# Routing the last layer's experts inside its attention loop instead of behind it

## The chip, the cores and the metric

The kernel runs on one core of one Trainium2 chip. The metric is the device time of one execution in microseconds; three runs of the kernel before gave 2447.2, 2453.79 and 2461.28 us, median 2453.79. The engines are PE (TensorE, matrix products), DVE (VectorE), ACT (ScalarE), POOL (GpSimd) and SP (SyncE, which only issues DMAs here). Each runs its own list of instructions; they wait for one another on semaphores.

## The reference

4096 tokens (64 sequences of 64) of width 256 pass through a token embedding and two layers. Each layer is an attention and a mixture of experts. The part that the change touches is the second half of the last block:

```
xn = rms(hidden, g1); q, k, v with 4-bit grouped weights, k and v quantised; causal attention, 8 heads
h      = hidden_states + o @ qgroup(w_o).T
hn     = rms(h, g2).reshape(T, D)
logits = hn @ w_gate.T
tv, ti = top_k(softmax(logits), 2);  tv = tv / sum(tv)          # two of eight experts per token
for e in range(8):
    up  = silu(hn @ qgroup(w1[e]).T) * (hn @ qgroup(w3[e]).T)
    moe = moe + rw[:, e:e+1] * (up @ qgroup(w2[e]).T)
return h + moe
```

## The kernel before, in words

The tokens lie as 32 tiles of 128 rows (TILES), 8 chunks of 4 tiles (CHUNKS, U). The phases follow one another, each closed by a barrier of all engines (`end_phase`): attention of the first layer; its experts together with the next attention (`ffn0_attn1`), which also unpacks and quantises the last layer's expert weights into DRAM; the last attention (`block1_weights`, `block1`); `route`; `experts`; `combine`.

`block1` is a software pipeline written out by hand. Every engine runs `step(t)` for t from -3 to 34, and in it handles several tiles at different stages: g = t+3 and f = t+2 (norm, projection, quantisation of keys and values, rotation), n = t+1 (transposes, scores), t itself (softmax, value product), b = t-1 (output projection, residual, second norm, `hn` rows) and c = t-2 (transposed high and low halves of hn, gate logits). The order of the `if` blocks in a step is the order on the engine. On POOL a step is: normalise the probabilities (L2330), add to h (L2336), the power for the norm (L2338), rotate queries (L2319, L2323), scale and rotate keys (L2348, L2319, L2323), and copy the hn rows to a buffer for all tiles (L2355). On DVE the main ones are L2489, L2494, L2499 (add the rotated halves, waits for POOL), L2503, L2441 to L2460 (extremes and scales), L2509, L2516, L2469, L2471, L2521 (hn rows), L2525, L2476, L2532 (logits out of PSUM). Behind the loop DVE picks the top two of all 32 tiles at once (`TopTwo.select`, L1257 to L1278) and copies gates and masks.

`route` loads two constants, stores the 4 MB residual h to DRAM (L2681), ranks each token within its expert by two matmuls against a triangle and ones (L2690), and computes on DVE a row number for each of the 8192 token and expert pairs, packed so that each expert begins at a multiple of 256 rows (L2707 to L2741). POOL then scatters the hn rows with 64 indirect DMAs (L2748) into `expert_rows_in`, which `ffn0_attn1` has filled with zeros by 39 DMAs from SP (L1547), each group of them behind a wait for a tile of that attention. `experts` runs 39 tiles of 256 rows in order; ACT loads tile n from row 256 n (L2842), PE and DVE read from a table which expert's weights the tile takes. `combine` loads h back, gathers both expert results of each row with 64 indirect DMAs on POOL (L3058), and DVE adds them (L3070).

The first layer already routes in another manner (`Places`, L1075 to L1204): each expert has its own region of CAP = 4352 rows; per chunk of four tiles the counts are carried on (`counted`), five small matmuls give the ranks (`tensor`), nine DVE operations give row numbers and shares (`vector`), and the rows are scattered as soon as their chunk is placed. At the end `tables` computes in 31 operations the first free row of each expert (for clearing the 256 rows behind it), the expert and the place of each of the 39 tiles, and packed row numbers for the results.

## Time and profile before

| | |
|---|---|
| median of three runs | 2453.79 us |
| profiled execution, its own time | 2457.56 us |
| its span in the profile | 2455.8 us |
| PE busy | 1730.5 us, 70% |
| DVE busy | 1500.7 us, 61% |
| POOL busy | 1384.6 us, 56% |
| ACT busy | 1262.7 us, 51% |

The profile shows one execution. Busy time is the sum of the instructions on an engine; the span is what all of them lie in. Lines such as L2499 are lines of the kernel before. Read from the stages' first and last instructions: last attention loop from 1187 to 1708 us, selection and routing to 1821, experts to 2364, combine to 2456.

### The profile page before, as it was taken

To read this page: it belongs to the slowest core of one execution; us is meant where nothing else is said; L and a number is where in the kernel's file an instruction comes from. 1 tells how busy PE (TensorE), PEld (TensorE's weight loads), DVE (VectorE), ACT (ScalarE), POOL (GpSimd) and SP (SyncE) were. 2 spreads that over 40 slices of the span, in tenths; PEclk is the share of its full clock that TensorE was granted. 3 is DMA by queue.
4 is the path that set the end of the run, shared out by engine and by line. 5 is a ranking of instruction groups with operands and counts; after the bars stand their busy time and mean duration, and the time that the engine had idled before them with its cause. 6 is when DMAs were issued, how large, how long until landed. Compare 5 with 4: busy or idle time off the path is not lost. (4 is left out here: it accounts for less than half of the span.)

```text
span 2455.8 us, 51052 instructions
## 1 busy us (share of the span) xinstructions
PE 1730.5 (70%) x16952; PEld 1326.0 (54%) x16953; DVE 1500.7 (61%) x3140; ACT 1262.7 (51%) x3131; POOL 1384.6 (56%) x1546
## 2 busy tenths in 40 slices
PE   3889985546547727783488888886019999999940
PEld 1567674334436615562266666664018888888830
DVE  3677764888876667768588888885103333333323
ACT  2667663467646747763366666664014444444420
POOL 5556455476754578840477888874643333333356
PEclk9899997767768969996699999998559999999975
DMA  4666552413446542312000000000346111111134
GB/s 122 179 172 176 157 140 58 168 62 119 168 143 211 184 141 86 126 64 81 7 1 1 1 1 1 1 1 1 151 151 259 38 38 38 38 43 34 38 140 147
DMA packets 150402, 226.43 MB, mean 92 GB/s; under 512 B 78288, under 2 KB 105168, under 8 KB 143696
## 3 DMA queue, kind: packets, MB, share of 16 engines
q1 hardware_dynamic: 125168, 165.87, 21.0%
q0 software_dynamic: 13824, 37.77, 4.8%
q10 hardware_dynamic: 11232, 20.45, 2.5%
q8 instruction: 107, 1.75, 0.3%
q14 instruction: 71, 0.58, 0.1%
HBM read 114.15 MB, written 109.90 MB: 91 GB/s over the span
## 5 line engine op out<-in xcount | busy, mean ns | idle before, releaser
L2829 POOL TENSOR_TENSOR ex_ul<-ex_u,ex_uh 128x256 f16<-128x256 f32 x273 | 183.3, 672 | 365.7 <-ACT ex_uh L2868 365.7
L2918 DVE SCALAR_TENSOR_TENSOR ex_u<-ex_silu,ex_scales,bank 128x256 f32<-128x256 f32 x273 | 131.0, 480 | 232.9 <-ACT ex_silu L2863 172.5
L2868 ACT CAST ex_uh<-ex_u 128x256 f16<-128x256 f32 x273 | 110.4, 405 | 204.3 <-DVE ex_u L2918 192.9
L988 POOL TENSOR_SCALAR ew_stage<-ew_stage,ew_lowest,ew_highest 128x128 f32<-128x128 f32 x216 | 187.0, 875 | 45.0 <-ACT ew_stage L980 34.1
L219 PE MATMUL bank<-ex_weights,ex_uh 128*128 x546 | 149.0, 273 | 23.9 <-POOL ex_ul L2829 23.8
L2863 ACT ACTIVATE ex_silu<-bank,ex_scales 128x256 f32<-128x256 f32 x273 | 129.3, 474 | 67.8 <-PE bank L221 65.6
L2982 PE MATMUL bank<-ex_xh,ex_weights 128*128 128x256 f16 x546 | 149.7, 274 | 8.5 <-SPq L2819 6.2
L2319 POOL TENSOR_TENSOR b_sin_part<-b_qkv,b_cos_sin 128x128 f32<-128x128 f32 (+1 forms) x128 | 134.7, 1073 | 27.9 <-ACT b_qkv L2378 25.4
L2983 PE MATMUL bank<-ex_xl,ex_weights 128*128 128x256 f16 x546 | 149.4, 274 | 0.0
L219 PE MATMUL bank<-ex_xh,ex_weights 128*128 128x256 f16 x546 | 149.4, 274 | 0.0
L220 PE MATMUL bank<-ex_xl,ex_weights 128*128 128x256 f16 x546 | 149.4, 274 | 0.0
L221 PE MATMUL bank<-ex_xh,ex_weights 128*128 128x256 f16 x546 | 149.3, 274 | 0.0
L220 PE MATMUL bank<-ex_weights,ex_uh 128*128 x546 | 149.0, 273 | 0.0
L221 PE MATMUL bank<-ex_weights,ex_ul 128*128 x546 | 148.8, 273 | 0.0
L1015 PE MATMUL bank<-ident,ew_stage 128*128 128x128 f32 x336 | 65.7, 333 | 112.6 <-DVE ew_stage L1004 84.4
L980 ACT ACTIVATE ew_stage<-ew_stage,ew_round,ew_inv_scale 128x128 f32<-128x128 f32 x336 | 138.0, 484 | 5.9 <-DVE ew_inv_scale L961 5.9
L436 POOL TENSOR_TENSOR a_s<-a_s,a_max 128x1024 f32<-128x1024 f32 x32 | 66.3, 2073 | 123.2 <-DVE a_max L568 123.2
L2368 ACT ACTIVATE b_s<-bank,b_minus_max 128x128 f32<-128x128 f32 x256 | 92.3, 393 | 80.1 <-DVE b_minus_max L2476 80.1
L480 ACT COPY a_qr<-bank 128x512 f32<-128x512 f32 x128 | 79.7, 723 | 91.1 <-PE bank L667 91.1
L1015 PEld LDWEIGHTS bank<-ident,ew_stage 128*128 128x128 f32 x336 | 48.5, 172 | 123.6 <-issue 86.6
L2902 DVE TENSOR_TENSOR ex_xl<-bank,ex_xh 128x512 f16<-128x512 f32 x39 | 27.0, 692 | 127.0 <-ACT ex_xh L2854 127.0
L2323 POOL TENSOR_TENSOR b_qkv<-b_qkv,b_cos_sin 128x1024 f32<-128x1024 f32 x64 | 101.5, 1585 | 5.0
(444 smaller groups left out, 6320.7 us busy)
## 6 DMA issues: line engine op xcount, KB each, us to landing
qr<-a_qr SPq DMA_DIRECT2D x32, 1024.0 KB, 4.8
ew_stage<-in_L_ffn_w SPq DMA_DIRECT2D x24, 896.0 KB, 6.2
wx<-ew_turned SPq DMA_DIRECT2D x8, 2240.0 KB, 10.0
ex_weights<-wx SPq DMA_DIRECT2D x8, 2240.0 KB, 8.9
a_srel<-qr SPq DMA_DIRECT2D x64, 256.0 KB, 4.7
f_xn<-routed_rows SPq DMA_DIRECT2D x39, 256.0 KB, 2.9
expert_rows_out<-f_silu_and_u SPq DMA_DIRECT2D x39, 256.0 KB, 2.3
expert_rows_in<-f_zero_rows SPq DMA_DIRECT2D x39, 256.0 KB
```

The costliest lines, as they stand in the source:

```text
L219: nc.tensor.matmul(out, a[0], b[0], start=start, stop=False)
L220: nc.tensor.matmul(out, a[0], b[1], start=False, stop=False)
L221: return nc.tensor.matmul(out, a[1], b[0], start=False, stop=stop)
L980: self.core.nc.scalar.activation(x, x, ACT.Identity, bias=self.magic[:, :], scale=self.col(self.inv, j)[:, g:g + 1])\
L988: self.core.nc.gpsimd.tensor_scalar(x, x, self.col(self.lo, j)[:, g:g + 1], self.col(self.hi, j)[:, g:g + 1], ALU.max, ALU.min).then_inc(s ...
L1015: last = self.core.nc.tensor.transpose(bk.tile(job)[:, n * P:(n + 1) * P], self.st[:, j % self.SLOTS, g, :], self.core.ident[:, :])
L2319: nc.gpsimd.tensor_tensor(sin[:, :, f, :], src[:, :, 1 - f, :], rot[:, 1, f * 64:(f + 1) * 64].unsqueeze(1).to_broadcast([P, n, 64]), ALU. ...
L2829: nc.gpsimd.tensor_tensor(ul[:, j % SL, :], uu[:, j % SL, :], uh[:, j % SL, :], ALU.subtract)\
L2863: nc.scalar.activation(sil[:, j % SL, :], bk.tile(("p", j))[:, 0:MT], ACT.Silu, scale=sc[:, j // FB, j % FB:j % FB + 1])\
L2918: nc.vector.scalar_tensor_tensor(uu[:, j % SL, :], sil[:, j % SL, :], sc[:, j // FB, FB + j % FB:FB + j % FB + 1], bk.tile(("p", j))[:, MT ...
L2982: nc.tensor.matmul(sums, wq, xh[:, i, kd, :], start=True, stop=False)
L2983: nc.tensor.matmul(sums, wq, xl[:, i, kd, :], start=False, stop=False)
```

## The change

The last layer takes over the manner of the first. `select` is cut in two, `pick` (top two and mask) and `gate` (gate values). In `block1`, once the fourth tile of a chunk has its logits, DVE picks and counts at the end of that step; two steps later DVE makes the gates, places the chunk and writes the row numbers; PE does the five rank matmuls ahead of the gate matmuls of that step, in columns 256 to 511 of PSUM bank 7; ACT does the exponential in between; POOL scatters one tile (two indirect DMAs) at the end of each of its steps, eight tiles behind, straight from a buffer of hn rows that now holds 16 tiles, and no longer copies them. `route` is gone: behind the loop stand the last chunk's placement, the tables, the last scatters, and eight DMAs of SP that clear the rows behind each expert's last. The rows go to `routed_rows`, the same tensor as in the first layer. ACT in `experts` reads each tile's place from the table before it issues the load. The residual h stays in SBUF through the experts, so its store and load are gone, as are the 39 clearing DMAs in `ffn0_attn1`.

```diff
@@ ffn0_attn1, SP
                     if later_step(i)[1] == 0:
                         weights(later_step(i)[0])
-                    if live(i):
-                        full(sp, "ax", i)
-                        for t in range(clears, (i + 1) * MTILES // TILES):
-                            sp.dma_start(a["rows_in"][t * MT:(t + 1) * MT, :].rearrange("(p b) d -> p (b d)", b=2), zero[:, :])\
-                                .then_inc(cleared, 16)
-                        clears = (i + 1) * MTILES // TILES
...
-                sp.wait_ge(cleared, 16 * MTILES)
@@ block1, SP
                 sp.dma_start(g2[:, :], a["L1_ffn_g2"].partition_broadcast(P)).then_inc(loaded, 16)
+                pl.load(sp, a)
+                sp.wait_ge(zeroed, 1)
+                sp.wait_ge(pl.s_table, pl.FREE_AT)
+                for e in range(E1):
+                    r = sp.value_load(pl.first_free[0:1, e:e + 1], min_val=0, max_val=E1 * CAP - MT)
+                    sp.dma_start(a["rows0_in"][bass.ds(r, MT), :].rearrange("(p b) d -> p (b d)", b=2), zero[:, :]).then_inc(s_z, 16)
+                sp.wait_ge(s_z, 16 * E1)
@@ block1, POOL
+                pool.memset(zero[:, :], 0.0).then_inc(zeroed, 1)
                 pool.wait_ge(loaded, 5 * 16)
+                def scatter(k):
+                    q = k // U
+                    pool.wait_ge(pl.s_at.sem, pl.s_at.value(q, pl.SLOTS_AT - 1))
+                    for i in range(2):
+                        pool.indirect_dma_start(out=a["rows0_in"],
+                                                out_offset=bass.IndirectOffsetOnAxis(ap=slots[:, k, i:i + 1], axis=0),
+                                                in_=hr[:, k % HR, :], in_offset=None).then_inc(s_sc.sems[q % (HR // U)], 16)
...
-                    if b.real():
-                        after(pool, d_hn, b, None, core.pool_waits)
-                        nc.gpsimd.tensor_copy(b.of(hn), hr[:, b.k % U, :]).then_inc(d_kept.sem, 1)
+                    if 0 <= t.k - 8 < TILES:
+                        scatter(t.k - 8)
                 steps(pool, step, AHEAD, BEHIND)
+                for k in range(TILES + BEHIND - 8, TILES):
+                    scatter(k)
+                for q in range(CHUNKS - HR // U, CHUNKS):
+                    pool.wait_ge(s_sc.sems[q % (HR // U)], s_sc.value(q // (HR // U)))
@@ block1, ACT
+                    if t.k >= 6 and t.k % U == 2:
+                        top.scalar(act, t.k // U - 1)
                 steps(act, step, AHEAD, BEHIND)
-                top.scalar(act, 0)
@@ block1, DVE
+                pl.start(dve)
+                ranks.open(dve)
+                def placed(q):
+                    top.gate(dve, q)
+                    dve.wait_ge(top.s_g.sem, top.s_g.value(q, 0))
+                    pl.vector(dve, q, ranks, q, slots, share)
...
-                        nc.vector.scalar_tensor_tensor(hr[:, b.k % U, :], xk[:, b.k % U, :], r2[:, k4], g2[:, :], ALU.mult, ALU.mult)\
+                        q = b.k // U - HR // U
+                        if q >= 0:
+                            dve.wait_ge(s_sc.sems[q % (HR // U)], s_sc.value(q // (HR // U)))
+                        nc.vector.scalar_tensor_tensor(hr[:, b.k % HR, :], xk[:, b.k % U, :], r2[:, k4], g2[:, :], ALU.mult, ALU.mult)\
...
-                        nc.vector.tensor_scalar(c.of(top.lg)[:, 0:8], bank("g")[:, 0:8], 1 / WS, None, ALU.mult)\
+                        nc.vector.tensor_scalar(top.lg[:, c.k % U, 0:8], bank("g")[:, 0:8], 1 / WS, None, ALU.mult)\
                             .then_inc(drained["g"].sem, 1)
+                        if c.k % U == U - 1:
+                            after(dve, drained["g"], c)
+                            top.pick(dve, c.k // U)
+                            pl.counted(dve, c.k // U)
+                        if c.k >= U and c.k % U == 1:
+                            placed(c.k // U - 1)
                 steps(dve, step, AHEAD, BEHIND)
-                after(dve, drained["g"], Tile(None, TILES - 1))
-                top.select(dve, 0)
-                dve.wait_ge(top.s_g.sem, top.s_g.value(0, 0))
-                nc.vector.tensor_copy(gates[:, :, :], top.gates[:, :, :])
-                nc.vector.tensor_copy(masks[:, :, :], top.mask[:, :, :])
+                placed(CHUNKS - 1)
+                pl.tables(dve, ranks, CHUNKS)
@@ block1, PE
                         free("x", g)
+                        q = (c.k - 1) // U - 1
+                        if q >= 0 and (c.k - 1) % U == 1:
+                            pe.wait_ge(ranks.drained(q), ranks.n_out(0, q))
...
                         free("g", c)
+                        if c.k >= U and c.k % U == 1:
+                            pl.tensor(pe, c.k // U - 1, ranks, c.k // U - 1)
...
+                pl.tensor(pe, CHUNKS - 1, ranks, CHUNKS - 1)
+                pl.totals(pe, ranks, CHUNKS)
@@ route: the whole function is removed
@@ experts, ACT
                 def load(c, i):
-                    tile = act.snap(2 * c + i) if not isinstance(c, int) else 2 * c + i
+                    n = 2 * c + i
+                    tile = act.value_load(tile_at[0:1, n:n + 1] if isinstance(n, int) else tile_at[0:1, bass.ds(n, 1)],
+                                          min_val=0, max_val=E1 * CAPT - 1)
@@ combine
-        h = sb("cb_h", [P, TILES, D], F32)
+        h = core.h
...
-                sp.dma_start(h[:, :, :], a["h_rows"]).then_inc(loaded, 16)
...
-                dve.wait_ge(loaded, 16)
```

## Rows read from the trace of the kernel before

**Rows 1.** Windows: stretch, its length, busy us (instructions) by engine, granted clock, DMA share, GB/s.

```profile
1224.00:1666.00 442.00, 392.23 (x2668) 275.89 (x2667) 381.26 (x694) 295.86 (x991) 349.53 (x346) 1.00 0.00 1
1666.00:1708.00 42.00, 29.33 (x205) 22.28 (x202) 19.94 (x46) 19.40 (x67) 19.59 (x23) 0.89 0.00 1
1708.00:1821.00 113.00, 2.08 (x4) 1.18 (x4) 20.43 (x139) 0.42 (x1) 61.87 (x64) 0.50 0.30 114
```

**Rows 2.** Timelines (start, us, instruction, [idle before]): logits, first and last scatter, first load.

```profile
1707.61 0.17 DVE L2532 TENSOR_SCALAR b_logits<-bank 128x8 f32<-128x8 f32 x1 [0.42 <-PE bank L221]
...
1731.96 1.14 POOL L2748 DMA_INDIRECT expert_rows_in<-hn,slot  x1 [25.92 <-DVE slot L2731]
...
1812.08 0.96 POOL L2748 DMA_INDIRECT expert_rows_in<-hn,slot  x1 [0.30 <-issue]
...
1820.62 0.91 ACTq L2842 DMA_DIRECT2D ex_rows<-expert_rows_in  x2
```

**Rows 3.** Timeline of POOL in one steady step of the attention loop.

```profile
1480.52 0.40 POOL L2355 COPY hn<-b_hn_rows 128x256 f32<-128x256 f32 x1
1482.46 1.90 POOL L2330 TENSOR_TENSOR b_s<-b_s,b_rsum 128x1024 f32<-128x1024 f32 x1 [1.54 <-DVE b_rsum L2503]
...
1486.24 0.55 POOL L2338 TENSOR_TENSOR b_rms<-b_sum_squares_eps,minus_half 128x1 f32<-128x1 f32 x1 [1.19 <-DVE b_sum_squares_eps L2516]
...
1501.29 0.55 POOL L2338 TENSOR_TENSOR b_rms<-b_sum_squares_eps,minus_half 128x1 f32<-128x1 f32 x1 [1.19 <-DVE b_sum_squares_eps L2516]
```

**Rows 4.** Timeline of DVE: L2447 with POOL idle, then the same steady step.

```profile
1200.32 0.16 DVE L2447 TENSOR_TENSOR b1kv_scale<-b1kv_max,b1kv_min 128x4 f32<-128x4 f32 x1
...
1480.68 1.58 DVE L2499 TENSOR_TENSOR b_qkv<-b_qkv,b_sin_part 128x1280 f32<-128x1280 f32 x1 [0.38 <-POOL b_qkv L2323]
...
1483.77 0.60 DVE L2447 TENSOR_TENSOR b1kv_scale<-b1kv_max,b1kv_min 128x4 f32<-128x4 f32 x1
...
1491.97 0.17 DVE L2532 TENSOR_SCALAR b_logits<-bank 128x8 f32<-128x8 f32 x1
...
1493.74 1.29 DVE L2489 TENSOR_TENSOR b_ol<-bank,b_oh 128x512 f16<-128x512 f32 x2 [0.90 <-ACT b_oh L2387]
```

**Rows 5.** Timelines of DVE and PE in the first layer: pick, counts, placement, rank matmuls.

```profile
563.80 0.37 DVE L1257 MAX8 f_top<-f_logits 128x8 f32<-128x8 f32 x4
...
566.58 0.17 DVE L1097 TENSOR_TENSOR f_counts<-f_counts,f_chunk_counts 128x8 f32<-128x8 f32 x1
...
542.90 0.18 DVE L1125 TENSOR_TENSOR f_rank<-bank,f_expert_numbers 128x32 f32<-128x32 f32 x1
...
545.08 0.22 DVE L1137 TENSOR_REDUCE f_shares<-f_slot_gates 128x8 f32<-128x64 f32 x1
...
667.31 0.30 PE L1105 MATMUL bank<-f_two_mask,f_before 128*128 128x32 f32 x2
...
668.12 0.39 PE L1109 MATMUL bank<-f_counts,f_ones 128*128 128x32 f32 x2
```

**Rows 6.** Timelines of DVE and SP in the first layer: tables and clears.

```profile
693.67 0.16 DVE L1163 COPY f_tables<-bank 128x8 f32<-128x8 f32 x1
...
703.82 0.20 DVE L1203 CAST f_packed_slots<-f_slot_values 128x64 int32<-128x64 f32 x1
...
695.62 8.40 SPq L1509 DMA_DIRECT2D routed_rows<-f_zero_rows  x8
```

**Rows 7.** Timelines: a first gather between compute, a held scatter, and DVE beside it.

```profile
954.38 1.07 POOL L1607 DMA_INDIRECT f_silu_and_u<-expert_rows_out,f_packed_slots  x1 [0.16 <-issue]
...
551.16 2.00 POOL L1573 DMA_INDIRECT routed_rows<-f_xn,f_slots  x1 [0.20 <-issue]
...
550.11 2.08 DVE L1004 SCALAR_TENSOR_TENSOR ew_stage<-ew_stage,ew_scaled_by 128x896 f32<-128x896 f32 x2
```

**Rows 8.** Waits in experts and combine: who waited for whom, us in total, times, longest.

```profile
DVE ex_scales L2911 <- issue: 13.3, 37, 0.4
...
DVE cb_h L3070 <- DMA cb_h<-h_rows: 16.4, 1, 16.4
```

More of the change, by code:

```diff
@@ L1041, in low, with __init__, open, tile @@
             .then_inc(bk.drained(job), 1)
+class OneBank:
+    def __init__(self, core, name, out):
+        self.out, self.filled, self.emptied = out, core.sem(f"{name}_full"), core.sem(f"{name}_drained")
+    def open(self, dve):
+        dve.sem_inc(self.emptied, 1)
+    def tile(self, job):
+        return self.out
+    def full(self, job):
+        return self.filled
+    def drained(self, job):
+        return self.emptied
+    def n_full(self, c, job):
+        return job + 1
+    def n_free(self, c, job):
+        return job + 1
+    def n_out(self, c, job):
+        return job + 2
 CAP = TOKENS + MT
@@ L1254, in select, with pick @@
     def select(self, dve, c):
+        self.pick(dve, c)
+        self.gate(dve, c)
+    def pick(self, dve, c):
         nc, lg = self.core.nc, self.lg[:, :, 0:8]
@@ L1539, in _ @@
                     dma(sp, d_yo, t, YO)
-                clears = 0
                 for i in range(a_first, a_last):
@@ L2193, in steps, with block1 @@
         step(Tile(None, k))
-def block1(core, a, hn, gates, masks):
+def block1(core, a, slot, share, tile_expert, tile_at):
     nc = core.nc
@@ L2755, in experts @@
-def experts(core, a, tile_expert):
+def experts(core, a, tile_expert, tile_at):
     nc = core.nc
@@ L3100, in program @@
             if upto > 3:
[L3101 to L3104 removed]
+                block1(core, a, slot, share, tile_expert, tile_at)
             if upto < 5:
@@ L3107, in program @@
                 return
-            route(core, a, hn, gates, masks, slot, share, tile_expert)
-        experts(core, a, tile_expert)
-        combine(core, a, slot, share, out)
+            experts(core, a, tile_expert, tile_at)
+            combine(core, a, slot, share, out)
 def constants():
```

133 lines of the change are left out of this document (18 added, 115 removed).

## The prediction

> **What bounds the kernel now.** I first read the windows view, stage by stage [rows 1]. From 1224 to 1666 us the attention loop of the last layer keeps PE, DVE and POOL all busy (392, 381 and 350 of 442 us) at full granted clock. From 1708 to 1821 us there is a hole of 113 us in which PE works 2 us and POOL 62. The timelines of single engines say what fills it [rows 2]: the last logits leave PSUM at 1707.78, the first scatter starts at 1731.96, the 64th ends at 1813.04 (one each 1.27 us, on POOL alone), and the first load of the experts is issued at 1820.62. That is 112.8 us from logits to experts: 24.2 of selection and placement, 81.1 of scatters, 7.6 for landing and the change of phase. Nothing else runs but a 4 MB store beside them, so shortening it moves the end one for one.
>
> Then I read one steady step of the loop, POOL beside DVE [rows 3, 4]. A step takes 15.05 us (L2338 at 1486.24 and 1501.29), and the 27 from 1260 to 1667 us are alike. Its cycle: DVE from L2499 (1480.68) to L2516 without a pause, then POOL from L2338 (1486.24) to the end of its last L2323 (1480.58, so 1495.63 one step on), which releases L2499 again. POOL has 1.54 us idle before L2330 and 1.19 before L2338; its copy of hn lies in a hole. DVE has 0.90 idle before L2489 and 0.38 before L2499. So what POOL or DVE gets beyond these idles lengthens each step. A second thing is in the rows: L2447 on four elements takes 0.60 us here, and took 0.16 at 1200.32 with POOL idle. It ends where POOL's L2330 ends (1484.36). Such DVE instructions wait for POOL's running one.
>
> **The change, part by part.**
>
> Tail after the last logits. Anchor T0 = 1707.78. The same code exists in the first layer [rows 5]: picking, gates and counts for one chunk last 2.95 us (563.80 to 566.75), placement 2.40 (542.90 to 545.30); the slot numbers are the sixth of its nine operations, 1.35 us in. Five rank matmuls take 1.2 us on PE (667.31 to 668.51) and run beside the gates. Slots stand at T0 + 0.15 + 2.95 + 0.3 (waiting for the last rank matmul) + 1.35 = T0 + 4.8. Tiles up to 26 are scattered in the loop, tile 27 on leaving it, and 8 scatters are left: 10.1 us, T0 + 14.9. With the same 7.6 us behind them the experts start at T0 + 22.5. Beside this SP reads eight first free rows and clears behind them: tables start at T0 + 6.0, the clears 1.95 later (693.67 to 695.62), issue takes 8.40 and landing about 2, so T0 + 18.4; the tables themselves take 10.35 (693.67 to 704.02) and end at T0 + 16.4 [rows 6]. Both are inside 22.5, by some 1 to 4 us: if the clears end last it costs 1. Saved: 112.8 - 22.5 = **90.3 us**. The bounds of this term: 86 (clears and phase change in a row) to 92.
>
> Scatters in the loop. A pair behind compute costs POOL 0.16 + 1.07 + 0.30 + 0.96 = 2.49 us [rows 2, 7]. It stands where the hn copy stood, at 1480.58. If it goes first, L2330 starts 2.49 after it instead of 1.88: +0.6. But L2499 becomes ready in the same 0.1 us, and with it a first scatter can be held: at 551.16 one took 2.00 instead of 0.96 and ended 0.97 after the L1004 of DVE beside it [rows 7]. Held until 1482.2, the pair ends near 1484.4, L2330 is 2.0 late; L2447 and what follows it on DVE then run freely before L2330 instead of waiting behind it, the 1.19 us before L2338 vanish, and the step grows by 0.8. Both orders give nearly the same; I take 0.75. Full steps with a scatter in front and POOL's rotations behind are t = 8 to 29, 22 of them: **16.5 us**. Bounds: 0 (POOL's 12.1 us a step, less 0.4 of copy, plus 2.5, is still under 15.05) and 2.0 each, 44.
>
> The Trainium skill, "SBUF — State Buffer", section "Who interferes with whom", says that a tensor_tensor with two SBUF inputs does not keep GpSimd from making descriptors, while a copy or tensor_scalar in a two-port mode does. The 2.00 us row disagrees: L1004 is of the two-input kind. By the rule only the first order is left, +0.6 a step and 13 us in place of 16.5; its warning of a descriptor stall would strike where a tensor_scalar meets the pair, and none stands there.
>
> Placement in the loop. In PE's step the five rank matmuls stand ahead of the gate matmuls, whose result L2532 takes at 1491.97 with no slack: +1.0. Then DVE does gates (four operations of 0.22) and placement, 3.3 together, behind L2532, with L2484 and L2489 queued behind them and PE waiting for L2489. Stepped through POOL's instructions of that stretch (0.4 to 0.7 each), seven of the thirteen need the port, and I count 0.55 of waits. Against it: L2484 no longer waits (0.4), the idles 0.90 and 0.38, and 0.6 that the scatter costs anyway. 1.0 + 3.3 + 0.55 - 0.4 - 0.9 - 0.38 - 0.6 = 2.6 us, six times, and 1 for the seventh, in an emptying loop: **16.6 us**. Picking and counts, 2.1 us by the same rows (2.95 less the gates), with 0.5 of waits: 0.3, seven times: **2.1 us**. Bounds of both together: 0 (all in idles, which grow as POOL becomes the limit) to 45 (each operation waits 0.3 more). PE's new wait for the drained rank bank and DVE's for old scatters (four chunks back) are met a step earlier: 0. ScalarE's small exponential, 0.2, falls into its idles before L2368: 0.
>
> Start of the phase. Three more loads are issued by SP behind the five, each 0.4, and DVE waits for them before its first xn: **+1 us** (0 to 4). The zero fill on POOL lies in its idle start.
>
> First layer. The 39 clears and SP's wait for each tile go; no engine but SP waited for them, and the last wx store waited for DVE. 0 (gain up to 3).
>
> Experts. ScalarE reads the tile's number from SBUF before each load. DVE's like reads leave 0.36 us (13.3 over 37) [rows 8]; ScalarE's sequencer has that between its casts, and the loads are a pair ahead. 0; if it delays the chain, 39 x 0.36 = 14.
>
> Combine. DVE waited 16.4 us for h [rows 8]; POOL's 64 gathers are issued all the same, and the last one sets the end. 0. The 4 MB store and load of h hid beside scatters and gathers. 0.
>
> **Sum.** -90.3 + 16.5 + 16.6 + 2.1 + 1 = -54.1 us. The profiled execution took 2457.56 us with a span of 2455.8, and -54.1 gives 2403.5; it stands 3.8 above the median of the runs, 2453.79, so 2399.7: **2400 us**.
>
> **Rivals.**
> (a) The loop hides most of it: POOL's and DVE's idles take the pick and half of the placement; 13 + 5 + 1 = 19 lost, 2383 us. For it: the idles sum to 2.7 on POOL. Against: the cycle has none.
> (b) PE's clock: the placement step leaves PE waiting some 3.5 us for L2489. In the loop's end, where PE is busy for 29 of 42 us, the granted clock was 0.89 on average against 1.00 in the full loop [rows 1]. PE works 392/442 x 15.05 = 13.4 us in a step; if a fifth of that runs at the lower level (1.2 GHz instead of 2.4) it takes 2.6 us more, 6 times: 15, 2415 us.
> (c) The experts' chain pays the reads: 14 more, 2414 us.
> (d) The other side: the port changes hands with each instruction, and each small DVE operation of the chunk (19 that use two inputs or copy) waits for a whole POOL instruction, mean 349.5/346 = 1.01 us [rows 1]. 7 x 19 x 1.01 = 134, less 12 of idles, with 17.5 of the rest: 140 lost against 90 won, 2504 us. It turns slower from 0.64 us a wait. For it: L2447. Against: such operations took 0.2 each in the first layer beside POOL's work [rows 5].
> (e) It doesn't do what it says: scatters pile up and the hole stays, 24 of it gone at most. Against: a pair a step is 2.5 of 15 us. 2446 us or so.
>
> **How the numbers follow.** The forecast 0.55, (a) 0.13, (b) 0.13, (c) 0.07, (d) 0.07, (e) 0.02, the rest 0.03 near no change. The likeliest with its own error is 2387 to 2416. The range for 8 in 10 adds most of (a) to (c) and the upper bound of the loop's terms: 2374 to 2438. A change below 0.5% (12 us) can't be told from none: faster 0.90, same 0.04, slower 0.06.
>
> **What would show it.** The step from L2338 to the next: 15.05 before, 15.8 in plain steps with scatters, about 18.5 with placement, 16 with a pick. The mean of the steps t = 8 to 29 near 16.6. The distance from the last logits to the experts' first load: 22.5. The scatter in the loop at 0.96 to 2.0 us. The experts stage at 543 us and the combine at 92, unchanged. I am wrong if the step grows by over 3 us on average, if the hole is over 30 us, or if the clock in the loop is below 0.95.

## The result and the profile after

The changed kernel took 2431.18 us (median of 4 runs, 2425.06 to 2434.45) against 2456.07 for the kernel before on the same chip: a ratio of 0.9899, 95% interval 0.9863 to 0.9936. It is faster by 25 us, where 54 were forecast. The measured time lies inside the range given (2374 to 2438), but the likeliest case and its own band (2387 to 2416) missed it.

Windows of the changed kernel (columns as in [rows 1]): the loop from its first full step, its emptying, the hole, the experts.

```profile
1241.00:1700.00 459.00, 386.64 (x2569) 272.58 (x2568) 397.36 (x833) 279.01 (x934) 367.29 (x340) 0.97 0.03 13
1700.00:1759.00 59.00, 41.36 (x268) 29.74 (x266) 33.16 (x85) 24.84 (x89) 37.13 (x36) 0.87 0.05 21
1759.00:1786.00 27.00, 2.91 (x12) 2.71 (x12) 13.94 (x62) 0.23 (x1) 14.21 (x15) 0.50 0.39 151
1786.00:2337.00 551.00, 510.20 (x4524) 439.04 (x4524) 188.44 (x390) 255.85 (x586) 182.73 (x273) 0.99 0.20 70
```

The hole, the stretch from the last logits to the experts' first load, was 113 us [rows 1] and is 27 us long. The loop is longer, and its granted clock is 0.97 and no longer 1.00. Timelines of the changed kernel (start, us, instruction): last logits, first scatter of the last chunk, last scatter, first load of the experts.

```profile
1758.81 0.17 DVE L2597 TENSOR_SCALAR b_logits<-bank 128x8 f32<-128x8 f32 x1 [0.42 <-PE bank L221]
...
1767.10 0.96 POOL L2361 DMA_INDIRECT routed_rows<-b_hn_rows,b_slots  x1 [0.30 <-issue]
...
1776.52 0.96 POOL L2361 DMA_INDIRECT routed_rows<-b_hn_rows,b_slots  x1 [0.30 <-issue]
...
1786.51 1.47 ACTq L2803 DMA_DIRECT2D ex_rows<-routed_rows  x2
```

Against [rows 2], the same landmarks give this ledger. "Loop" is from the first xn on DVE (1193.37 before, 1191.37 after) to the end of the last drain of logits (1707.78, 1758.98); "experts" is from their first load to the last ex_y.

| stage | before | after | difference | forecast |
|---|---|---|---|---|
| up to the first xn | 1193.4 | 1191.4 | -2.0 | +1 |
| loop | 514.4 | 567.6 | +53.2 | +35.2 |
| last logits to first load | 112.8 | 27.5 | -85.3 | -90.3 |
| experts | 542.6 | 549.4 | +6.8 | 0 |
| the rest | | | -1.1 | 0 |
| span | 2455.8 | 2427.4 | -28.4 | -54.1 |

So the question is the loop's 18 us, then the experts' 7 and the hole's 5.

A step with a scatter pair, no pick and no placement, POOL and then DVE, in the changed kernel (it answers to [rows 3, 4]):

```profile
1360.92 2.38 POOL L2361 DMA_INDIRECT routed_rows<-b_hn_rows,b_slots  x1 [0.17 <-issue]
1363.60 0.97 POOL L2361 DMA_INDIRECT routed_rows<-b_hn_rows,b_slots  x1 [0.30 <-issue]
1364.59 1.91 POOL L2381 TENSOR_TENSOR b_s<-b_s,b_rsum 128x1024 f32<-128x1024 f32 x1
...
1367.96 0.57 POOL L2389 TENSOR_TENSOR b_rms<-b_sum_squares_eps,minus_half 128x1 f32<-128x1 f32 x1 [0.78 <-DVE b_sum_squares_eps L2578]
...
1360.85 1.49 DVE L2561 TENSOR_TENSOR b_qkv<-b_qkv,b_sin_part 128x1280 f32<-128x1280 f32 x1 [0.38 <-POOL b_qkv L2374]
...
1363.85 0.15 DVE L2509 TENSOR_TENSOR b1kv_scale<-b1kv_max,b1kv_min 128x4 f32<-128x4 f32 x1
1364.04 2.52 DVE L2511 TENSOR_SCALAR b1kv_scale<-b1kv_scale 128x4 f32<-128x4 f32 x1
```

The first scatter is held while DVE adds the rotated halves and ends 0.96 after them (1362.34, 1363.30). b_s starts 3.84 after the keys' last rotation and not 1.88. L2509 is free, as forecast. L2511, the next one on DVE, begins at 1364.04, while the second scatter still runs (to 1364.57), and ends only at 1366.56, with b_s (1366.50): it stands for both. POOL's wait before b_rms falls from 1.19 to 0.78 and does not vanish: the step is 16.6, not 15.8.

That looked like the whole answer, 22 steps of 1.6 instead of 0.75. The first experiment showed that it was not.

### The profile page after: what moved, and what is told of

It is laid out like the page before. It is cut to its first block and busy times, and to the rows that moved or that the text cites. A ratio compares the mean times of both kernels' runs of the same rounds, so it can differ in the third digit from the quotient of the medians.

```text
span 2427.4 us, 51505 instructions
## 1 busy us (share of the span) xinstructions
PE 1748.7 (72%) x17030; PEld 1337.0 (55%) x17031; DVE 1536.1 (63%) x3274; ACT 1259.2 (52%) x3139; POOL 1375.8 (57%) x1515
## 5 line engine op out<-in xcount | busy, mean ns | idle before, releaser
L219 PE MATMUL bank<-b_woh,b_oh 128*128 128x256 f16 x256 | 75.0, 293 | 53.6 <-DVE b_ol L2551 49.6
```

The costliest lines, as they stand in the source:

```text
L219: nc.tensor.matmul(out, a[0], b[0], start=start, stop=False)
```

## The experiments

Times are medians; the ratio is to the kernel before on the same chip, with its 95% interval. "Loop" is read from each profile as in the table above, and a step goes from one b_rms on POOL to the next. Names that come up often: b_ol is the low half of the value product, which PE's output projection waits for; b_x_and_attention is DVE's sum of that projection and the input, so a wait there is a wait for PE; b_kv are keys and values under quantisation. A "clock drop" is a stretch in which the granted clock of TensorE reads 0.50, its lower level of 1.2 GHz. "The port" is short for what DVE and POOL, by these rows, can't use at the same time.

**1. All scatters behind the loop.** `HR = TILES`, `scatter(t.k - 8)` taken out of the step, and behind it `for k in range(TILES): scatter(k)`.

> The changed kernel with all 64 scatters behind the attention loop (the ring for the rows holds 32 tiles); picks, rank matmuls and placement stay in the loop. My theory: of the 53 us by which the loop grew, some 35 are the scatter pairs (22 steps of 16.6 where a step without them is 15.0), since the first scatter of a pair waits for the VectorE addition of the rotated parts, and 18 are picks and placement. Then the loop (first b_xn to last b_logits) falls from 567.6 to about 532, a plain step is 15.0 to 15.1 again, the stretch from the last logits to the first row load of the experts grows from 27.5 to about 88 (64 scatters at 1.27), and the whole is about 2453. Rival: the pair costs 0.75 a step as I forecast, and the rest of the growth is the picks' and the placement's, or a lower TensorE clock: the loop falls by 16 only, to about 551, the plain step stays above 15.8, and the whole is about 2472.

2481.83 us, ratio 1.0110 (1.0089 to 1.0131). The loop took 561.1 us, 6.5 less, and not 35. Both sides missed the whole (2453 and 2472), and the rival was nearer. The plain step is 14.97 as my theory said, but a chunk's steps are 17.7 (pick), 16.9, 17.7 (placement), 15.0. The picks, forecast at 0.3, are dear here, and so is the step behind them. Windows of 1 us of this kernel show PE alone (busy, granted clock) in a pick step, and the timeline its first matmul there:

```profile
1313.00:1314.00 1.00, 0.00 (x0) 1.00 0.00 0
1314.00:1315.00 1.00, 0.41 (x3) 0.78 0.00 0
1315.00:1316.00 1.00, 1.00 (x6) 0.50 0.00 0
1318.00:1319.00 1.00, 1.00 (x10) 1.00 0.00 0
...
1314.59 0.37 PE L219 MATMUL bank<-b_woh,b_oh 128*128 128x256 f16 x1 [2.48 <-DVE b_ol L2549]
```

PE stood 2.48 us waiting for b_ol, which the picks on DVE delay, and then ran its output projection at half the clock (1.2 GHz) for over 3 us. DVE's b_x_and_attention waited 1.64 for it. In the pick steps of the changed kernel in which PE waited 1.64 or 1.74 us here, no such wait followed.

**2. The pair in other places of POOL's step.** In the split form the first scatter goes between the addition to h and `after(pool, d_ms, b)`, the second stays at the end:

```
                        if 0 <= t.k - 8:
                            scatter(t.k - 8, (0,))        # e3_hole: (0, 1)
                        after(pool, d_ms, b)
...
                        scatter(t.k - 8, (1,) if b.real() else (0, 1))
```

> The changed kernel with the first scatter of each pair put between GpSimd's h addition and b_rms, where it waits 0.8 to 1.2 us for VectorE, and the second left at the end of the step. My theory (what a scatter costs is what the hole it stands in doesn't hold, and the port that VectorE's addition holds at the end of the step): first one +0.25, second one 0.17 + 1.4 held + 0.97 less the 1.88 that were there anyway, +0.67; the plain step with scatters falls from 16.6 to about 15.95, the loop by some 15 us to 552, the whole to about 2412. Rival: GpSimd is the bound of the step, each scatter costs 0.8 wherever it stands: no change, 2427.

2427.12 us, ratio 0.9890 (0.9869 to 0.9910): nothing gained, and the loop is 566.6. The plain step is as the theory says, 15.73 (15.95 expected), and the sum is not. Six full steps, instead of four, hold a wait of 1.3 us or more at b_x_and_attention. The step after each is 16.8 to 17.0, about what it was with the pair unsplit, so the split gains nothing there. (By the granted clock the changed kernel has seven drops in its full steps and this one six; why three of the seven show no such wait is told in 7.)

> The changed kernel with both scatters of each pair between GpSimd's h addition and b_rms. My theory: neither meets the VectorE addition; the pair takes 0.17 + 0.97 + 0.30 + 0.97 = 2.4 in a hole of 1.2, +1.2 to 1.4 a step against a step without scatters: about 16.35 instead of 16.6, the loop 561, the whole about 2421; no scatter over 1.3 us, and b_s starts 1.9 after the keys' last rotation again. Rival (GpSimd is the bound and place doesn't matter): 16.6 and 2427. Another: b_hn_rows, which waits for b_rms, is late for TensorE, and the step grows by the whole 2.4: 17.4, 2445.

2444.76 us, ratio 0.9966 (0.9952 to 0.9980), loop 585.0. No scatter is over 1.08 us and the plain step is 15.83, so the first theory is right that no scatter is held, too high for the plain step (16.35) and 24 us too low for the whole. The whole is what the third forecast said, 2445, but not by its step of 17.4: seven steps hold a wait of 1.3 us or more at b_x_and_attention and take 17.8 to 20.1, and each is followed by one of 17.7 to 18.0 with a first operation on b_kv of 3.4 us. The number of that forecast is luck.

**3. The experts' row loads on SyncE.**

```
                for c in range(FIRST, PAIRS - 1):          # FIRST = 4, on SyncE
                    for at, dc, i in TURNS:
                        sp.wait_ge(bk.full(("x", i)), bk.n_full(c + dc, ("x", i)))
                        tile = sp.value_load(tile_at[0:1, n:n + 1], ...)
                        sp.dma_start(xin[:, i, :, :]..., a["tiles0_in"][bass.ds(tile, 1)]...)
```

> The changed kernel with the experts' row loads of pairs 5 to 19 issued by SyncE, which also reads the table of tiles, in place of ScalarE. The experts took 6.8 us more than before: 1.4 up to the first result, and then 0.15 more for each tile, whatever expert. My theory: the 0.15 is ScalarE's reading of the table (and the load issue behind it) between the cast of a turned tile and the next SiLU; with SyncE the tiles from the fifth pair on come at 27.1 us a pair again and not 27.4, the experts fall from 550.1 to about 546, the whole to about 2423. Rival: the 0.15 is memory or PE's (rows in other places of DRAM, weights): 27.4 a pair stays, 2427.

2426.02 us, ratio 0.9883 (0.9867 to 0.9900). From the pair where SyncE takes over, a pair of tiles takes 27.08 us and not 27.40, 28 pairwise distances alike; experts 545.3. The clocked difference of the whole lies within the intervals, the per-tile one does not. ScalarE around a turned tile, before, after, and with the loads on SyncE:

```profile
2043.14 0.35 ACTq L2842 DMA_DIRECT2D ex_rows<-expert_rows_in  x1
2043.21 0.58 ACT L2854 CAST ex_xh<-bank 128x512 f16<-128x512 f32 x1
2044.06 0.47 ACT L2863 ACTIVATE ex_silu<-bank,ex_scales 128x256 f32<-128x256 f32 x1 [0.27 <-PE bank L221]
```

```profile
2012.77 0.58 ACT L2815 CAST ex_xh<-bank 128x512 f16<-128x512 f32 x1
2013.32 0.35 ACTq L2803 DMA_DIRECT2D ex_rows<-routed_rows  x1
2013.77 0.47 ACT L2824 ACTIVATE ex_silu<-bank,ex_scales 128x256 f32<-128x256 f32 x1 [0.41 <-PE bank L221]
```

```profile
2013.19 0.58 ACT L2823 CAST ex_xh<-bank 128x512 f16<-128x512 f32 x1
2014.04 0.47 ACT L2832 ACTIVATE ex_silu<-bank,ex_scales 128x256 f32<-128x256 f32 x1 [0.27 <-PE bank L221]
```

The load used to be issued under the cast's start; with the tile's number to be read it is issued at the cast's end, and the next SiLU comes 1.00 after the cast's start instead of 0.85.

**4. TensorE kept busy, one step too early.** 18 matmuls of constants into a bank that is overwritten, ahead of the wait for b_ol, in PE's steps with `c.k % U in (U - 1, 1)`; in the second form 4 more before the scores; in the third also all scatters behind the loop.

> The changed kernel with 18 matmuls of constants (fp16, 256 columns, results overwritten) on TensorE ahead of its wait for b_ol, in the steps that pick and the steps that place. With the scatters moved behind the loop, the loop still took 561 of its 568 us: a chunk's four steps are 17.7 (pick), 16.9, 17.7 (placement) and 15.0, and in the pick step TensorE stood for 2.48 us before b_ol and then ran 3 us at a granted clock of 0.50. My theory now: VectorE's picks delay b_ol, TensorE idles and falls to 1.2 GHz, and its late matmuls lengthen this step and the next; a TensorE that is kept busy there loses the delay alone. Then the clock in the pick steps is 1.00, the pick steps fall from 17.4 to 17.7 towards 16.1 and the placement steps from up to 18.9 to at most 17.7: the loop falls from 567.6 by 8 to 14 us, the whole to about 2416. Rival: the steps are long by VectorE's 20 and 13 more instructions themselves and the clock is a side effect: the granted clock is 1.00, and the loop stays at 567 (or grows by up to 2, where the added matmuls end late).

2460.29 us, ratio 1.0022 (1.0007 to 1.0038), loop 594.8.

> As before (18 matmuls of constants ahead of b_ol in the steps that pick and place), and 4 more in every step from the first pick on, ahead of TensorE's wait for b_qt at the scores, where it idles 0.5 to 1.2 us and where the clock fell at 1402.8 in the profile of the changed kernel. Theory (clock): granted clock 1.00 from 1318 to 1700, no step over 17.7, the loop down by 12 to 20 us to about 552, the whole about 2411. Rival (VectorE's instructions): the clock is 1.00 and the loop stays at 567; the four matmuls in the way of the scores would add at most 0.1 a step, 3 us.

2456.11 us, ratio 1.0003 (0.9989 to 1.0018), loop 591.3.

> All scatters behind the loop (its loop was 561 us, with no scatter in it) and TensorE kept busy in both places. What the picks and the placement cost by themselves: if the clock is what made them dear, a chunk's steps are 15.6 (pick), 15.0, 16.0 to 17.0 (placement, with the 1.2 us of rank matmuls) and 15.0, some 62.5 instead of 67.2, and the loop falls from 561 to about 530 (my forecast for picks and placement alone was 514.4 + 18.7 = 533); the whole from 2482 to about 2452. Rival: 67 a chunk and 561 stay.

2522.21 us, ratio 1.0272 (1.0250 to 1.0294), loop 595.1. The three lie 44, 45 and 70 us above the theory and 26 to 40 above the rival, and they don't test the clock. DVE picks at the end of its step, so PE's long wait comes in its next one; the constants stood in steps with little idle time. What they did show was the loop's second rhythm. Already the first steps, which hold no added matmul, took 16.73 in place of 14.96; all that differed there was the order of two waits of PE (`free("y", b)` now ahead of the wait for b_ol, in every step). POOL and DVE in such a step (start, us):

```profile
1283.29 2.94 POOL L2370 TENSOR_TENSOR b_sin_part<-b_qkv,b_cos_sin 128x512 f32<-128x512 f32 x2
...
1283.30 1.80 DVE L2531 SCALAR_TENSOR_TENSOR b_kv<-b_kv,b1kv_lowest_highest 128x512 f32<-128x512 f32 x1 [0.60 <-ACT b_kv L2456]
...
1286.70 2.56 DVE L2586 SCALAR_TENSOR_TENSOR b_hn_rows<-b_x_and_attention,b_rms,b_g 128x256 f32<-128x256 f32 x1
```

And in a 15.0 step of the changed kernel:

```profile
1273.67 3.45 POOL L2370 TENSOR_TENSOR b_sin_part<-b_qkv,b_cos_sin 128x512 f32<-128x512 f32 x2
...
1273.62 0.69 DVE L2531 SCALAR_TENSOR_TENSOR b_kv<-b_kv,b1kv_lowest_highest 128x512 f32<-128x512 f32 x1 [0.54 <-ACT b_kv L2456]
...
1275.92 1.48 DVE L2586 SCALAR_TENSOR_TENSOR b_hn_rows<-b_x_and_attention,b_rms,b_g 128x256 f32<-128x256 f32 x1
```

Whoever starts first goes first. In the changed kernel DVE's first operation on b_kv began ahead of POOL's rotation in 23 steps, by 0.03 us or more, and was short in all of them; it began behind it in six, by 0.01 to 0.55, and was long in all six. In the two above, with DVE ahead by 0.05 us its operation takes 0.69 and POOL's rotation waits for it; with POOL ahead by 0.01 the same operation takes 1.80 and b_hn_rows 2.56. The second is a step of 16.7 to 16.9, with or without scatters; so it costs 1.9 over a step of 14.97 and only 0.2 to 0.3 over one of 16.6. The Trainium skill, "SBUF — State Buffer", section "Who interferes with whom", says that the issue order decides who blocks. By that rule, the trace agrees: 0.69 against 1.80. In the changed kernel, the split pair and the kernel with late scatters, DVE waited 1.3 us or more at b_x_and_attention in 16 full steps, and all 16 were followed by a step of this slow rhythm. The kernel before had two slow steps, at 1243.66 and 1621.71, which the prediction overlooked (there it says 27 steps alike from 1260 to 1667; the one at 1621.71 is 16.73).

**5. The rank matmuls a step earlier.** `pl.tensor` ahead of the wait for b_ol where `c.k % U == 0`, and DVE reads the ranks there.

> The changed kernel with the rank matmuls (1.2 us on TensorE) taken out from between the transposes of b_hn_rows and the gate matmuls, where VectorE's drain of the logits then waits 2.4 us, and put one step earlier ahead of the wait for b_ol; VectorE reads the ranks (0.2 us) in that step, and the rest of the placement stays where it is. Theory: the placement step loses 1.0 to 1.2 us and, with less idle time on TensorE, some of its clock drops; the step before gains at most 0.3: loop down by 5 to 8 us, the whole to about 2421. Rival: the placement's cost is VectorE's 13 instructions, 2.7 us, not the matmuls: within 2 us of 2427.

2424.39 us, ratio 0.9882 (0.9860 to 0.9905), loop 562.8: the 5 us of the theory in the loop, though the intervals of the whole overlap. Placement steps fell to 17.3 to 18.5 from 17.7 to 18.9.

**6. The port order fixed.** `after(pool, d_quant, f, 0)` ahead of POOL's rotation of the queries, with the split pair, and in the kernel before.

> The kernel with the scatter pair split over two places, and GpSimd waiting before it rotates the queries until VectorE's first operation on b_kv (0.69 us) is done. The traces so far show two rhythms of a step: where VectorE's operation on b_kv starts 0.47 us after b_rms it is 0.69 us long and the step 15.0 (15.7 with the split pair); where it is ready at 0.53 or later, GpSimd's rotation at 0.52 has the port first, the operation takes 1.6 to 1.8 and b_hn_rows 2.56 in place of 1.48, and the step is 16.7 to 16.9 with or without scatters. In the first rhythm the rotation waits for that operation anyway (1.77 for its first half), so the added wait costs 0 to 0.1 a step. Theory (who has the port first decides): no b_kv operation of over 0.8 us as the first of a step, no b_hn_rows over 1.5, the step after a pick 15.7 to 15.9 and not 16.9, the loop 566 less 6 to 8, the whole 2420 in place of 2427. Rival: those steps are long because of what came late from the pick (TensorE, ScalarE) and the port order is only their sign: 16.9 stays, and the wait adds up to 3 us: 2430.

2435.51 us, ratio 0.9923 (0.9899 to 0.9947). The loop is 574.9. The order is what makes the slow rhythm: L2531's counterpart is 0.69 in every full step, b_hn_rows 1.5, and the step behind a pick 16.1 to 16.4, not 16.9. It is 16.4 even behind the two picks (1576.47, 1644.73) in which DVE waited over 1.5 us at b_x_and_attention, so the late projection alone doesn't make a slow step. But the wait costs 0.4 in the plain steps, since POOL now waits 0.74 for the semaphore:

```profile
1456.57 0.69 DVE L2534 SCALAR_TENSOR_TENSOR b_kv<-b_kv,b1kv_lowest_highest 128x512 f32<-128x512 f32 x1 [0.55 <-ACT b_kv L2459]
...
1457.43 3.09 POOL L2370 TENSOR_TENSOR b_sin_part<-b_qkv,b_cos_sin 128x512 f32<-128x512 f32 x2 [0.74 <-DVE b_kv L2534]
```

The wait isn't all that this kernel pays. Its granted clock drops in ten steps between 1318 and 1690 (0.95 in the window shown in 7), and most of its placement steps are 19.2 in place of 17.7.

> The kernel before, with the same added wait of GpSimd. It ran in the first rhythm in all but two steps (16.7 at the start and at 1621). Theory: those two fall to 15.1, the other 28 grow by 0 to 0.1 each: 2450 to 2454, no change that can be measured. Rival: the wait costs its whole 0.7 a step, 2475.

2461.88 us, ratio 1.0039 (1.0025 to 1.0053). No slow step, but all at 15.4: between the theory and its rival, and the remedy is worse than the ill.

**7. TensorE kept busy in the right steps.** With the order of waits elsewhere untouched:

```
                        if n.real() and c.k >= U and c.k % U in (0, 2):
                            free("y", b)
                            busy("y", 18)
                        for i in range(2):
                            after(pe, drained[f"o{i}"], b)
```

> The changed kernel with 18 matmuls of constants on TensorE ahead of its wait for b_ol in the steps right after a pick's and a placement's VectorE work, which are the ones where it idles 2.2 to 2.8 us. The earlier trial had them one step too early (they ran in steps with 0.6 us of idle time, delayed the projection by 1.5 us and turned every step to the slow rhythm), so it said nothing on the clock. Theory (the idle time drops the clock, the slow projection makes the step and the next one long): granted clock 1.00 in those steps, VectorE no longer waits 1.3 to 1.7 us for TensorE at b_x_and_attention, pick steps at most 16.4 and placement steps 17.7 to 17.9; loop 567.6 less 8 to 11, the whole about 2418. Rival: the clock comes back by itself in time, and nothing of the length is its: 2427.

2419.22 us, ratio 0.9867 (0.9839 to 0.9895), loop 556.8, 10.8 less. The pick steps are 16.1 (one 17.8), the placement steps 17.4 after the first, and no step after a pick is slow. The same window of five kernels: changed, late scatters, constants in the right steps, split with the wait of POOL, and late scatters with constants (experiment 8). The clock is the column after the five engines.

```profile
1318.00:1690.00 372.00, 310.90 (x2047) 218.05 (x2045) 320.51 (x680) 223.46 (x751) 302.71 (x280) 0.97 0.04 15
```

```profile
1318.00:1690.00 372.00, 314.68 (x2111) 221.32 (x2109) 320.34 (x700) 225.78 (x759) 258.63 (x244) 0.98 0.00 1
```

```profile
1318.00:1690.00 372.00, 328.87 (x2310) 237.52 (x2309) 332.53 (x696) 227.91 (x763) 313.39 (x285) 1.00 0.04 15
```

```profile
1318.00:1690.00 372.00, 315.83 (x2056) 224.29 (x2054) 293.63 (x681) 225.27 (x754) 302.59 (x281) 0.95 0.04 15
```

```profile
1318.00:1690.00 372.00, 339.92 (x2402) 246.65 (x2400) 328.20 (x719) 235.19 (x789) 270.25 (x254) 1.00 0.00 1
```

And PE's first matmul of the output projection after a pick, in the changed kernel and with the constants:

```profile
1515.56 0.37 PE L219 MATMUL bank<-b_woh,b_oh 128*128 128x256 f16 x1 [2.48 <-DVE b_ol L2551]
```

```profile
1511.54 0.27 PE L219 MATMUL bank<-b_woh,b_oh 128*128 128x256 f16 x1 [0.52 <-issue]
```

The changed kernel's clock drops in seven full steps, this one's in none. Four of the seven drops come at the output projection, as above, and show as a wait at b_x_and_attention. Three (at 1368.6, 1402.8 and 1679.2) come earlier in the step, at the scores, and show no such wait. A window of PE alone and the matmuls at the second of them, in the changed kernel:

```profile
1403.00:1404.00 1.00, 1.00 (x6) 0.50 0.03 8
...
1399.97 1.09 PE L2633 MATMUL bank<-ident,b_s 128*128 128x128 f32 x8 [0.78 <-POOL b_s L2381]
1402.28 1.64 PE L2640 MATMUL bank<-b_qt 128*128 128x128 f32 x8 [1.22 <-ACT b_qt L2428]
```

Step by step against this kernel, the seven steps with a drop hold 8.5 of the 10.8 us (those at the scores 0.7, 1.1 and 1.1) and the four slow steps behind a late projection only 0.9.

> Split scatter pair, GpSimd's wait for the first b_kv operation, and the constants on TensorE in the idle time of the right steps. Theory: the four steps of a chunk are 17.7 (placement), 15.8, 16.4 (pick), 15.8 = 65.7, where the split alone had 17.69 + 15.73 + 17.76 + 16.90 = 68.1: loop 566 less 15 to 18, the whole about 2410. Rival (all these are signs, VectorE's and GpSimd's work is the bound): 2425.

2425.03 us, ratio 0.9887 (0.9858 to 0.9917), loop 564.9. The wait for the port eats what the rest gives, and between 1318 and 1690 the clock still drops at the scores of five steps (the three placement steps among them are 19.2, the other three 18.1).

**8. No scatters in the loop and no clock drops.** The edits of 1 and 7 together.

> All scatters behind the loop, and the constants on TensorE in the idle times after a pick's and a placement's work. If the clock drops are what made the loop without scatters 561 us long, its chunk is 15.0 + 16.4 (pick) + 15.0 + 17.7 (placement) = 64.1 in place of 67.2, no step of 16.9 follows a pick, and the loop is 561 less 18 to 22, some 541; picks and placement then cost 1.4 and 2.7 a step, 7 x 4.1 less what the emptying loop hides, 26, and the scatters as they were (556.7 with the constants) 16, which is my forecast for them (16.5). Rival: 561 stays, and picks and placement cost 46 of themselves. The whole is 2460 by the first, 2480 by the second.

2462.98 us, ratio 1.0036 (1.0017 to 1.0056), loop 541.3: as the theory said. The steps are 14.97, 16.4 (pick), 14.97, 17.7 (placement), and the clock is 1.00; one step, behind the first pick, is slow (16.85), as one was in the kernel before. In its pick steps the output projection starts where it did in experiment 1, 10.79 and 10.80 us after b_rms (steps at 1373.03 and 1371.06), and the step is 16.38 and not 17.69 with a next one of 14.97 and not 16.86: the constants changed the speed of the projection, not its start. With 1 and 7 this splits the loop's growth: 541.3 - 514.4 = 26.9 for picks and placement, 556.8 - 541.3 = 15.5 for the scatters, 567.6 - 556.8 = 10.8 for the clock drops and the slow steps they start. The split depends on the order of taking out: without scatters the clock drops and their slow steps are worth 19.8 (561.1 - 541.3) and not 10.8, and taken out alone the scatters gave back only 6.5 and not 15.5. That isn't for more drops, six against seven. It is because the late kernel's six drops all come at the projection, and a slow step stands behind each, which costs 1.9 there, 11 us in all, and 0.9 in all where the plain step is 16.6 already. A pick step of this kernel, DVE and then POOL:

```profile
1379.45 0.65 DVE L1293 TENSOR_TENSOR b_gate_exp<-b_logits,b_top 128x32 f32<-128x32 f32 x1
...
1380.71 0.49 DVE L1301 TENSOR_TENSOR b_two_mask<-b_replaced,b_logits 128x32 f32<-128x32 f32 x1
...
1381.57 0.95 DVE L2544 TENSOR_SCALAR b_xn<-h,b_mean_var,b_rstd 128x256 f32<-128x256 f32 x1
1382.44 1.28 DVE L2549 TENSOR_TENSOR b_ol<-bank,b_oh 128x512 f16<-128x512 f32 x2
...
1379.43 1.18 POOL L2399 TENSOR_TENSOR b_qkv<-b_kv,b1kv_scale 128x256 f32<-128x256 f32 x2
```

Where L1293 came up at another time it took 0.18 or 0.19: in this kernel's first pick step, of 15.65, and in the first three of the changed kernel, whose PE waited 1.64 or 1.74 there and not 2.35 to 2.48.

**9. Do they add?** The split pair, the constants and the loads on SyncE (g1); with them the rank matmuls of 5, 24 and 4 constants, and two tiles a step in the emptying loop (g2); the changed kernel with constants and loads alone (g3).

> Split scatter pair, constants on TensorE in the right idle times, the experts' loads on SyncE. If the three causes add: a chunk's four steps are 17.6 (placement), 15.7, 16.4 (pick), 15.7 = 65.4 where the changed kernel with the constants alone had 66.7: loop 556.7 less 8, 549; experts 546; the whole about 2406. Rival: in the split form the next step falls into the slow rhythm of 16.9 with or without a clock drop, and the loop is 557 to 560 as with the constants alone: 2415.

2408.44 us, ratio 0.9834 (0.9816 to 0.9852), loop 550.9.

> The same with the rank matmuls a step earlier (24 constants in the longer idle time after a placement, 4 after a pick), and the last scatters of the seventh chunk two to a step, in which GpSimd had nothing else. Theory: the placement step 0.3 to 1.0 us shorter (17.0), 6 of them; the last scatter 2 us nearer to the last logits: 3 to 6 us less than the kernel without, about 2402. Rival: the placement's cost is VectorE's 13 instructions alone and the tail ends with the tables of tiles: no more than 1 us less.

2403.08 us, ratio 0.9806 (0.9783 to 0.9829), loop 550.7. The placement steps fell from 17.70 to 17.33, the last pick step grew by 1.5; the first load comes 25.7 after the last logits, not 26.7. Its lead over g1 is not resolved.

> The changed kernel with the constants on TensorE and the experts' loads on SyncE, scatter pairs as they were. If they add: 2415.8 in the profile less 4, 2412, the loop 556.7 again. It tells what the split pair is worth beside it: by the theory 5 to 8 us less for the split, by the rival none.

2418.25 us, ratio 0.9874 (0.9851 to 0.9896), loop 558.3. So the split pair, worth nothing alone, is worth 7.4 us of loop against g3, and 5.9 against the 556.8 of experiment 7. (In g3 the clock still drops at the scores of two placement steps, 18.6 in place of 17.4; in g1's full steps it drops in none.) POOL in g1's plain step:

```profile
1423.64 2.35 POOL L2361 DMA_INDIRECT routed_rows<-b_hn_rows,b_slots  x1 [0.17 <-issue]
1426.02 1.91 POOL L2381 TENSOR_TENSOR b_s<-b_s,b_rsum 128x1024 f32<-128x1024 f32 x1
1427.88 0.73 POOL L2387 TENSOR_TENSOR h<-h,b_x_and_attention 128x256 f32<-128x256 f32 x1
1428.78 1.02 POOL L2361 DMA_INDIRECT routed_rows<-b_hn_rows,b_slots  x1 [0.16 <-issue]
```

The scatter in the hole takes the place of the wait, and the one at the end is held for 1.4 in time that was idle before. g1 and g2 beat both kernels.

**10. The clears put back,** on a buffer that nobody reads, with SyncE's waits for each tile.

> The changed kernel with the 39 clears of 256 KB put back where they were in the first layer's phase, with their waits, but on a buffer that nobody reads. If the 3.8 us that the last layer's phase begins earlier are theirs, its first load comes 3 to 4 us later than in the changed kernel (about 1187.5 for 1183.8) and the whole is 2431 by the profile; if they are not, both stay within 1 us of 1183.8 and 2427.

2435.40 us, ratio 0.9937 (0.9916 to 0.9959). The first xn comes at 1195.45 instead of 1191.37, as the theory says. But the kernels without clears and with nothing changed ahead of it have it anywhere from 1186.2 to 1199.8, and the kernel before with POOL's added wait (6), which has the clears, at 1178.1. So one profile tells nothing here, and the intervals of the whole overlap. Whether the 2 to 4 us ahead of the loop come from the change at all stays open.

## Why the prediction was wrong

- *The tail, -90.3.* Right in kind, and 5 us short: -85.3. Slots stand at T0 + 5.8, not 4.8. The tiles of the seventh chunk are still leaving POOL until 1766.8, so the last eight scatters begin 2.3 us after their slots; I had let them start at once. The last one ends at T0 + 18.5 (14.9 forecast), and 9.0 and not 7.6 follow. The clears are not what ends last: they landed at 1777.38, the last scatter at 1778.88. The cause of the other 1.4 wasn't tried. The hole is 27.5, under the 30 named as the limit.
- *Scatters, +16.5.* The sum held, 15.5, but by compensation. In a plain step they cost 1.6 (0.75 forecast), because L2511 stands until b_s ends; the working supposed that all of DVE's scale operations would run ahead of it, and that no tensor_scalar would meet the pair, which L2511 does. The scatter beside it took 0.97 all the same; it is DVE that waited. In pick and placement steps they cost nothing, 16.15 against 16.38 and 17.44 against 17.69. The split pair's 15.73 is the 0.75 that I had expected of the pair as it stood.
- *Placement, 2.6 a step.* Right in size: 17.7 against 15.0 where the clock holds. Its seven terms were not measured one by one.
- *Picks, 0.3 a step.* **The failed step.** It is 1.4 without a clock drop. DVE's 17 instructions lie in the stretch where POOL scales the keys; two of the two-input ones take 0.5 and 0.65 instead of 0.2, b_xn behind them 0.95 instead of 0.79, and PE waits 1.9 us longer for b_ol, 2.48 against 0.58. I gave the picks 0.5 of waits and subtracted the idles of both engines. Against the kernel before, the 26.9 us of experiment 8 are, within 0.2, six placement steps, 16.3 (15.6 forecast), six picks, 7.7 (1.8 forecast), and the emptying loop with the seventh of each, 5.1 (1.3 forecast); plain steps that are 0.09 shorter, in which POOL no longer copies the hn rows, give 2.4 back. Together that is 8 of the 18 us.
- *PE's clock, rival (b).* **The other failed step, in that it was left out of the sum.** It was named, for placement steps, at 15 us with a chance of 0.13; the runs give 10.8 with the scatters in the loop and 19.8 without, and the drops come in pick steps too. The granted clock of the loop is 0.97, above the 0.95 I had set as the sign, because half speed for some 3 us in seven steps hardly shows in a mean over the loop. Windows of 1 us show all seven; a wait of 1.3 us or more at b_x_and_attention shows only the four at the projection.
- 8 + 11 - 1 for the scatters makes the loop's 18.
- *Experts, 0.* **Failed, +6.8**: 1.4 until the first result and 0.15 a tile. This is rival (c) at a smaller price: I read the 0.36 of DVE's reads as the price or nothing, and "a pair ahead" covers the load, not the ScalarE between a cast and its next SiLU. The 1.4 go with the landing of the first row load. In three profiles (before, before with the wait of 6, g3) it landed 2.6 to 3.0 us after its issue and the first result came 28.1 to 28.6 after it; in the other sixteen it landed after 8.6 to 9.4 and the first result came after 29.7 to 30.5. In those sixteen SyncE's first weights were issued 0.4 ahead of it, but in g3 too, so the order of issue alone doesn't settle it, and no run tried it.
- *Start, +1, and first layer, 0 to -3.* The first xn waits 1.82 for the last of the added loads, where before it came 5.81 and now 7.60 after the phase's first load: +1.8. The phase began 3.8 earlier; whether that is the change's is open, as said.
- *Rivals.* (a) is refuted by 541.3: picks and placement are not hidden. (d), with each small instruction waiting 1 us, is refuted too: most waited 0 to 0.5. (e) is refuted by the hole of 27 us. On the rule of the Trainium skill, "SBUF — State Buffer", section "Who interferes with whom", that the prediction cites, the measurement decides: the first of a pair took 2.35 to 2.38 us beside DVE's addition of two SBUF inputs and ended 0.96 behind it, 1.05 with no such neighbour at its start, so this kind of instruction does hold a scatter here.

## What to carry to other kernels

Work put into the idle time of one engine is priced by whom it makes late, not by the idle time: here 2.6 us of picks made TensorE stand for 2.5 us, in two of three such pick steps its clock was halved, and the late projection turned the next step into the slower order of two engines. A finely interleaved loop has discrete rhythms, so take costs out together before judging one of them: the scatters alone were worth 6.5 us and the split pair alone nothing, but 15.5 and 6 to 7 with the clock held, as a slow step takes the same time with the cost in it or out of it. A register read ahead of a DMA is better off on an engine that computes nothing: here 0.15 us a tile.

## What the runs showed of the hardware

- In the changed kernel's full steps TensorE waited seven times 2.35 to 2.76 us for b_ol, and at four of these its clock dropped, with matmuls at 0.37 and not 0.27 for some 3 us; after waits of 1.64 or 1.74 it did not. Three more drops came at the scores, behind a wait of 0.8 to 0.9 and one of 1.2. With constants that cut the long waits to 0.5 to 0.8 the clock stayed at 1.00 in experiments 7 and 8, but two drops at the scores were left in g3, so it is no clean rule.
- A VectorE tensor_scalar on 128 x 4 elements took 2.48 to 2.52 us where it began during a scatter of GpSimd that a multiplication of 128 x 1024 followed, and ended with the multiplication; the same took 0.66 beside the addition to h.
- A VectorE addition of two SBUF inputs (128 x 1280) held a scatter for 1.3 us: 2.35 to 2.38 in place of 1.05.
- A shift of 0.05 us between two engines decides over 1.7 us of a step, and the order of two waits in another engine's list was enough to shift it.
